# FFN of a one-core Trainium2 kernel: ScalarE's two groups get a PSUM bank each, VectorE's six groups share two in place of three

## Chip, core and metric

The kernel runs on one core of a Trainium2 chip. The metric is the time on the device in microseconds (us); the median of several executions is compared.

## What is computed

Four layers on x of 2 x 512 tokens by 512 channels, all in float32 accuracy: a gated FFN whose silu outputs are pruned to the larger half of each row (`attn_a`), a gated FFN with weights quantised in groups of 128 input channels (`ffn`), an attention layer of 32 heads (`attn_b`), and `ffn` again with the same weights. The change lies in `ffn`:

```python
def dequantize(imatrix, scales, zeros, group_size, out_dtype):
    rs = jnp.repeat(scales, group_size, axis=0)
    rz = jnp.repeat(zeros, group_size, axis=0)
    return ((imatrix.astype(rs.dtype) - rz.astype(rs.dtype)) * rs).astype(out_dtype)
...
gate = jax.nn.silu(jnp.dot(x, gate_proj))   # gate_proj, up_proj: 512 x 1792
up = jnp.dot(x, up_proj)
return jnp.dot(gate * up, down_proj)        # down_proj: 1792 x 512
...
x = x + _L0_attn_a_ref(_layernorm(x, axis=-1), ...)
x = x + _L0_ffn_ref(_layernorm(x, axis=-1), ...)
x = x + _L0_attn_b_ref(_layernorm(x, axis=-1), ...)
x = x + _L0_ffn_ref(_layernorm(x, axis=-1), ...)
```

## The kernel before, in words

Each engine has its own program, written out by hand, and they wait for each other on semaphores that count finished instructions. Tokens are taken in two chunks of 512, so `ffn` runs four times: `ffn_chunk(0, 0)`, `(0, 1)`, `(1, 0)`, `(1, 1)`, called chunks 0 to 3 here.

A chunk goes through 14 blocks of 128 inner channels (`FB`). Activations are held as a float16 high and low part. The weight codes (integer minus zero point) are exact in float16, so one product with one quantisation group is two matmuls of 128x128 by 128x512 into one PSUM bank (`group`, the matmul of L1590). The scale differs by quantisation group, so the four groups of the inner sum aren't accumulated in PSUM: each gets its own bank, and is scaled as it leaves it. Group 0 of gate and of up go to ScalarE (`evict`, L756: scaled copy to `gate_sum` or `up_sum`). Groups 1 to 3 go to VectorE (`add_gate`, L1180, and `add_up`, L1191: times scale, plus the sum so far). G1 here is gate's group 1, U3 is up's group 3; G0 and U0 are ScalarE's.

When G3 is in, ScalarE takes the silu (L761), VectorE multiplies with the up sum (`ffn_product`, L1197), ScalarE makes the high half (L765), GpSimd the low half (L542), and TensorE takes the block through the down projection, `down` (L1439 to L1441): four steps of three matmuls, which accumulate in banks 0 to 3 over the whole chunk. Those steps come two blocks later. TensorE's order in turn n is

```python
for n in range(FB + 1):
    for k, (early, late) in enumerate(((0, "U2"), ("G1", "U3"), (1, "G2"), ("U1", "G3"))):
```

with a down step of block n-2 after each pair; U2 and U3 belong to block n-1, and 0 and 1 are G0 and U0 (`for_act`). `dve_turn` numbers VectorE's groups in that order, G1, G2, U1, G3 of block 0 first, then U2, G1, U3, G2, U1, G3 in each turn. VectorE evicts in the same order, with the product after U3. The banks:

- ScalarE's groups all use bank 4. Each waits until the one before is evicted.
- VectorE's groups 1, 2, 3 use banks 6, 5, 7, for gate and for up. In the order of the turns that is a rotation over three banks: a group waits for the eviction of the one three turns before.

Between G3 of a turn and U2 of the next, VectorE also does other work (`between`). In chunk 0 it is the last pair of the pruning stage of the layer before (`last_pair`: step, mask, largest, finish, verify, prune) and the statistics of a layernorm; in chunks 1 and 2 statistics and scaling of the next layernorm; in chunk 3 nothing. In chunk 1 GpSimd also splits the attention weights in two halves (`attn_part`), after its low half in each turn. In the last turn, `drain` puts the transposes of the next stage into banks that have come free.

Of the kernel before, what the change touches and what calls it, by code (L numbers as in the profile page):

```python
# [16 lines left out]
ACT = mybir.ActivationFunctionType  # L17
# [28 lines left out]
def hybrid_layers(nc, x_in, w_gate_t, w_up_t, w_down_t, qkvw, qkvb, ow, ob,  # L46
# [3 lines left out]
    TILES = TOK // P  # L50
# [6 lines left out]
    FB = IF // P  # L57
# [29 lines left out]
    with ctx:  # L87
# [63 lines left out]
        at = 2 * FB * H  # L151
# [161 lines left out]
            return t if t < 5 else 8 + 4 * (t - 5)  # L313

        def ln_bank(i, j):
            return {0: (3, 4, 5, 0), 1: (1, 2, 3, 4), 3: (0, 1, 2, 3)}.get(i, (4, 6, 5, 7))[j]

        def ln_tiles(i):
            return (1, 2, 0, 3) if i == 2 * CHUNKS else range(CH)
# [23 lines left out]
        def dve_turn(n, what):  # L343

            if n == 0:
                return ("G1", "G2", "U1", "G3").index(what)
            if n == FB:
                return 4 + 6 * (FB - 1) + ("U2", "U3").index(what)
            return 4 + 6 * (n - 1) + ("U2", "G1", "U3", "G2", "U1", "G3").index(what)

        def gate_scale(g, ib):
            return scales[:, g * FB + ib:g * FB + ib + 1]

        def up_scale(g, ib):
            return scales[:, SG + g * FB + ib:SG + g * FB + ib + 1]
# [289 lines left out]
        def _(act):  # L645
# [107 lines left out]
            def evict(m, b, k, ib):  # L753

                act.wait_ge(act_full, 2 * m + k + 1)
                act.activation((gate_sum, up_sum)[k][b], ps[:, 4, :], ACT.Copy,  # L756
                               scale=(gate_scale, up_scale)[k](0, ib)).then_inc(act_evicted, 1)

            def silu(d0, ib, b):
# [90 lines left out]
        def _(dve):  # L850
# [322 lines left out]
            def add_gate(d0, n, g):  # L1173

                dve.wait_ge(dve_full, d0 + dve_turn(n, f"G{g}") + 1)
                if g == 1:
                    dve.wait_ge(act_evicted, 2 * (d0 // 6) + 2 * n + 1)
                else:
                    dve.wait_ge(dve_evicted, d0 + dve_turn(n, f"G{g - 1}") + 1)
                dve.scalar_tensor_tensor(gate_sum[n % 2], ps[:, (6, 5, 7)[g - 1], :], gate_scale(g, n),  # L1180
                                         gate_sum[n % 2], ALU.mult, ALU.add).then_inc(dve_evicted, 1)

            def add_up(d0, n, g):

                at = n if g == 1 else n + 1
                dve.wait_ge(dve_full, d0 + dve_turn(at, f"U{g}") + 1)
                if g == 1:
                    dve.wait_ge(act_evicted, 2 * (d0 // 6) + 2 * n + 2)
                else:
                    dve.wait_ge(dve_evicted, d0 + dve_turn(at if g == 3 else n, f"U{g - 1}") + 1)  # L1190
                dve.scalar_tensor_tensor(up_sum[n % 2], ps[:, (6, 5, 7)[g - 1], :], up_scale(g, n),  # L1191
                                         up_sum[n % 2], ALU.mult, ALU.add).then_inc(dve_evicted, 1)

            def ffn_product(m0, d0, n):
# [241 lines left out]
        def _(pe):  # L1436
# [147 lines left out]
            def ffn_chunk(f, c, drain=lambda k: None):  # L1584
# [3 lines left out]
                def group(w, bank, g, ib, full):  # L1588
                    for part in range(2):
                        mm = pe.matmul(ps[:, bank, :], w[:, g, ib * P:(ib + 1) * P], x_in[part][:, g, :],  # L1590
                                       start=part == 0, stop=part == 1)
                    mm.then_inc(full, 1)

                def for_act(ib, k):

                    if 2 * ib + k >= 1:
                        pe.wait_ge(act_evicted, 2 * (m0 + ib) + k)
                    group((fg, fu)[k], 4, 0, ib, act_full)

                def for_dve(n, what):  # L1600

                    turn = dve_turn(n, what)
                    if turn >= 2:
                        pe.wait_ge(dve_evicted, d0 + (turn - 1 if turn == D_CHUNK - 1 else max(1, turn - 2)))
                    g = int(what[1])
                    group(fg if what[0] == "G" else fu, (6, 5, 7)[g - 1], g,
                          n - 1 if what in ("U2", "U3") else n, dve_full)

                def down(ib, j):
# [37 lines left out]
                for n in range(FB + 1):  # L1647
                    for k, (early, late) in enumerate(((0, "U2"), ("G1", "U3"), (1, "G2"), ("U1", "G3"))):
                        if n < FB:
                            if early in (0, 1):  # L1650
                                for_act(n, early)
                            else:
                                if f == 0 and c == 0 and n == 0 and early == "U1":
                                    pe.wait_ge(da_added, TILES - 2)
                                for_dve(n, early)
                        if 1 <= n <= FB if k < 2 else n < FB:
                            for_dve(n, late)
                        if n >= 2:
                            down(n - 2, k)
                        if n == FB and k >= 2:  # L1660
                            if k == 2:
                                pe.wait_ge(act_evicted, 2 * (m0 + FB))
                            else:
                                pe.wait_ge(dve_evicted, d0 + dve_turn(FB - 1, "U1") + 1)
                            drain(k - 2)
                pe.wait_ge(dve_evicted, d0 + D_CHUNK)
                drain(2)
# [186 lines left out]
```

## Time and profile before

| | us |
|---|---|
| median of 3 runs | 846.89 |
| lowest, highest | 845.48, 847.25 |
| the profiled execution: its time | 848.42 |
| the profiled execution: its span, from first to last instruction | 846.6 |
| mean granted TensorE clock in it | 0.987 |

The profile is one execution. Times in it are us from its first instruction. A matmul's recorded end is a model of the pipelined engine, so one takes 0.38 us on the record while the next starts 0.216 us after it; start times are the firmer ones. "Idle before" is the engine's recorded idle time ahead of an instruction, and the name behind the arrow is what ended it.

### The profile page before, as it was taken

How to read it: one execution, taken by the hardware profiler on the slowest of the kernel's cores; microseconds unless marked ns; L12 is line 12 of the kernel's file. 1: busy time of each engine (PE TensorE's matmuls, PEld its weight loads, DVE VectorE, ACT ScalarE, POOL GpSimd, SP SyncE). 2: the span in 40 equal slices, each digit the busy share in tenths (PEclk: the TensorE clock that was granted, in tenths of full speed). 3: DMA queues.
4: the chain of work that ended last, by engine and by line, in shares of the span. 5: the costliest groups of instructions: out<-in, count | busy, mean ns of one | idle time of the engine just before them, and what ended most of it. 6: DMA issues, size and time to landing. Idle time of an engine off the chain costs nothing.

```text
span 846.6 us, 11812 instructions
## 1 busy us (share of the span) xinstructions
PE 797.0 (94%) x4073; PEld 330.1 (39%) x4073; DVE 691.9 (82%) x1201; ACT 429.9 (51%) x588; POOL 440.7 (52%) x648
## 2 busy tenths in 40 slices
PE   8999999988899969999999999998999899999997
PEld 4545554543334524444533211111123344444443
DVE  7786746759999768898857799998998789878875
ACT  6786556465334224443302488885873544444442
POOL 0387877965676207766664948944802221223211
PEclk9999999999999989999999999998999999999999
DMA  9755543331222050000170103214533000000001
GB/s 366 228 150 153 159 144 107 107 105 38 57 58 55 1 223 1 1 1 1 38 112 2 36 17 64 61 30 52 47 27 29 0 1 1 1 26 26 1 1 50
DMA packets 49337, 54.54 MB, mean 64 GB/s; under 512 B 11660, under 2 KB 40316, under 8 KB 49276
## 3 DMA queue, kind: packets, MB, share of 16 engines
q1 hardware_dynamic: 41980, 47.86, 20.7%
q0 software_dynamic: 7296, 5.91, 4.2%
q8 instruction: 32, 0.52, 0.3%
q14 instruction: 29, 0.24, 0.1%
HBM read 41.02 MB, written 2.10 MB: 51 GB/s over the span
## 4 chain that ended last, share of the span: by engine, by line
PE 59%; DVE 24%; ACT 6%; issue 4%; POOL 4%; DMA 2%; SPq 0%; DVEq 0%; ACTq 0%
PE ps L1590 16%; DVE work L1340 13%; PE ps L1439 12%; PE ps L1441 11%; PE ps L1440 11%; ACT work L667 3%; PE ps L1752 3%; DMA x<-in_x 2%; PE ps L1725 2%; DVE wa L1180 2%; DVE wa L1191 2%; POOL work L542 1%; POOL wa L563 1%; PE ps L1537 1%; DVE work L948 1%
## 5 line engine op out<-in xcount | busy, mean ns | idle before, releaser
L1590 PE MATMUL ps<-work,wf 128*128 128x512 f16 x896 | 233.2, 384 | 11.2 <-ACT wa L756 3.8
L542 POOL TENSOR_TENSOR work<-work 128x512 f16<-128x512 f32 x56 | 64.9, 1159 | 218.0 <-ACT work L765 218.0
L1340 DVE TENSOR_REDUCE work<-ps 128x1 f16<-128x512 f32 x256 | 159.4, 682 | 11.0 <-PE ps L1725 10.7
L818 ACT ACTIVATE wa<-ps 128x1024 f32<-128x1024 f32 x128 | 126.6, 1025 | 50.9 <-PE ps L1738 50.9
L1180 DVE SCALAR_TENSOR_TENSOR wa<-ps,work,wa 128x512 f32<-128x512 f32 x168 | 125.1, 745 | 23.0 <-PE ps L1590 15.8
L1191 DVE SCALAR_TENSOR_TENSOR wa<-ps,work,wa 128x512 f32<-128x512 f32 x168 | 125.3, 746 | 14.2 <-PE ps L1590 7.7
L1590 PEld LDWEIGHTS ps<-work,wf 128*128 128x128 f16 x896 | 85.6, 99 | 126.4 <-ACT wa L756 8.6
L756 ACT ACTIVATE wa<-ps,work 128x512 f32<-128x512 f32 x112 | 76.1, 679 | 99.5 <-PE ps L1590 99.5
L1439 PE MATMUL ps<-wa,work 128*128 128x512 f16 (+1 forms) x328 | 120.8, 368 | 3.7 <-DVE work L1051 2.0
L1441 PE MATMUL ps<-wa,work 128*128 128x512 f16 (+1 forms) x328 | 120.8, 368 | 0.0
L1440 PE MATMUL ps<-wa,work 128*128 128x512 f16 (+1 forms) x328 | 120.7, 368 | 0.0
L1439 PE MATMUL ps<-wf,work 128*128 128x512 f16 x208 | 79.0, 380 | 6.0 <-POOL work L542 5.3
L1725 PE MATMUL ps<-work 48*128 48x512 f16 x224 | 70.5, 390 | 10.9 <-DVE work L1340 8.2
L1441 PE MATMUL ps<-wf,work 128*128 128x512 f16 x208 | 78.8, 379 | 0.0
L1440 PE MATMUL ps<-wf,work 128*128 128x512 f16 x208 | 78.8, 379 | 0.0
L761 ACT ACTIVATE work<-wa 128x512 f32<-128x512 f32 x56 | 35.3, 630 | 79.9 <-DVE wa L1180 79.8
L667 ACT ACTIVATE work<-work,cur 128x1376 f16<-128x1376 f32 x48 | 68.8, 1435 | 6.3 <-DVE cur L939 3.3
L515 POOL TENSOR_TENSOR work<-work 128x256 int32<-128x256 int32 x56 | 48.7, 869 | 43.1 <-DMA work<-in_gate_w 36.6
L1738 PE MATMUL ps<-work 49*128 49x512 f16 x224 | 58.3, 387 | 0.5 <-ACT wa L818 0.5
L1725 PEld LDWEIGHTS ps<-work 48*128 48x128 f16 x224 | 16.5, 93 | 99.1 <-DVE work L1340 88.8
L765 ACT ACTIVATE work<-work 128x512 f16<-128x512 f32 x56 | 35.3, 630 | 29.8 <-DVE work L1197 27.8
L1439 PEld LDWEIGHTS ps<-wa,work 128*128 128x128 f16 x328 | 32.2, 98 | 39.3 <-DVE work L1051 2.4
(153 smaller groups left out, 1193.5 us busy)
## 6 DMA issues: line engine op xcount, KB each, us to landing
work<-in_gate_z SPq DMA_DIRECT2D x28, 128.0 KB, 2.9
work<-in_gate_w SPq DMA_DIRECT2D x28, 128.0 KB, 3.1
work<-in_up_z SPq DMA_DIRECT2D x28, 128.0 KB, 2.9
work<-in_up_w SPq DMA_DIRECT2D x28, 128.0 KB, 3.0
work<-in_down_z SPq DMA_DIRECT2D x28, 128.0 KB, 3.0
work<-in_down_w SPq DMA_DIRECT2D x28, 128.0 KB, 2.2
work<-in_down_s SPq DMA_DIRECT2D x28, 128.0 KB, 2.9
work<-in_qkvw SPq DMA_DIRECT2D x1, 3072.0 KB, 10.1
```

The lines of the kernel that those rows point to most:

```text
L542: pool.tensor_tensor(h_t[b][1], h_f[b], h_t[b][0], ALU.subtract).then_inc(hf_lo, 1)
L667: act.activation(scratch16[:, j, :], v_abs[n % 2][:, j, :], ACT.Sign, scale=-1.0, bias=cur[:, j:j + 1], accum_out=signs[:, j:j + 1]).then_ ...
L756: act.activation((gate_sum, up_sum)[k][b], ps[:, 4, :], ACT.Copy, scale=(gate_scale, up_scale)[k](0, ib)).then_inc(act_evicted, 1)
L818: act.activation(probs[kb % PB][:, t % 2, :, :], ps[:, 3 + t % 2 * 2:5 + t % 2 * 2, :], ACT.Exp, scale=HD ** -0.5).then_inc(exp_done, 1)
L1180: dve.scalar_tensor_tensor(gate_sum[n % 2], ps[:, (6, 5, 7)[g - 1], :], gate_scale(g, n), gate_sum[n % 2], ALU.mult, ALU.add).then_inc(dve ...
L1191: dve.scalar_tensor_tensor(up_sum[n % 2], ps[:, (6, 5, 7)[g - 1], :], up_scale(g, n), up_sum[n % 2], ALU.mult, ALU.add).then_inc(dve_evict ...
L1340: dve.tensor_reduce(maxima[:, p % 2, at:at + 1], ps[:, r % 3, :], AX, ALU.max).then_inc(max_done, 1)
L1439: pe.matmul(dst, st[0], mv[0], start=first, stop=False)
L1440: pe.matmul(dst, st[0], mv[1], start=False, stop=False)
L1441: return pe.matmul(dst, st[1], mv[0], start=False, stop=last)
L1590: mm = pe.matmul(ps[:, bank, :], w[:, g, ib * P:(ib + 1) * P], x_in[part][:, g, :], start=part == 0, stop=part == 1)
L1725: pe.matmul(ps[:, r % 3, :], stack_of(0, slot, 1)[rows, 0, qt * P:(qt + 1) * P], stack_of(1, slot, 1)[rows, 0, :], start=True, stop=True). ...
```

## The change

ScalarE's gate groups stay in bank 4, its up groups move to bank 7, and each waits for the eviction of the last group in its own bank. VectorE's groups take banks 6 and 5 in turn (`dve_bank`), and each waits for the eviction two turns before. The waits and the order of banks at the chunk's end, and the wait for the last residuals of the first layer ahead of the first use of bank 7, follow.

```diff
         def ln_bank(i, j):
-            return {0: (3, 4, 5, 0), 1: (1, 2, 3, 4), 3: (0, 1, 2, 3)}.get(i, (4, 6, 5, 7))[j]
+            return {0: (3, 4, 5, 0), 1: (1, 2, 3, 4), 3: (0, 1, 2, 3)}.get(i, (4, 7, 6, 5))[j]
...
+        def dve_bank(n, what):
+            return (6, 5)[dve_turn(n, what) % 2]
...
             def evict(m, b, k, ib):
-                act.activation((gate_sum, up_sum)[k][b], ps[:, 4, :], ACT.Copy,
+                act.activation((gate_sum, up_sum)[k][b], ps[:, (4, 7)[k], :], ACT.Copy,
...
             def add_gate(d0, n, g):
-                dve.scalar_tensor_tensor(gate_sum[n % 2], ps[:, (6, 5, 7)[g - 1], :], gate_scale(g, n),
+                dve.scalar_tensor_tensor(gate_sum[n % 2], ps[:, dve_bank(n, f"G{g}"), :], gate_scale(g, n),
...
             def add_up(d0, n, g):
-                dve.scalar_tensor_tensor(up_sum[n % 2], ps[:, (6, 5, 7)[g - 1], :], up_scale(g, n),
+                dve.scalar_tensor_tensor(up_sum[n % 2], ps[:, dve_bank(at, f"U{g}"), :], up_scale(g, n),
...
                 def for_act(ib, k):
-                    if 2 * ib + k >= 1:
-                        pe.wait_ge(act_evicted, 2 * (m0 + ib) + k)
-                    group((fg, fu)[k], 4, 0, ib, act_full)
+                    if ib >= 1:
+                        pe.wait_ge(act_evicted, 2 * (m0 + ib) + k - 1)
+                    if f == 0 and c == 0 and ib == 0 and k == 1:
+                        pe.wait_ge(da_added, TILES - 2)
+                    group((fg, fu)[k], (4, 7)[k], 0, ib, act_full)
 
                 def for_dve(n, what):
                     turn = dve_turn(n, what)
                     if turn >= 2:
-                        pe.wait_ge(dve_evicted, d0 + (turn - 1 if turn == D_CHUNK - 1 else max(1, turn - 2)))
+                        pe.wait_ge(dve_evicted, d0 + turn - 1)
                     g = int(what[1])
-                    group(fg if what[0] == "G" else fu, (6, 5, 7)[g - 1], g,
+                    group(fg if what[0] == "G" else fu, dve_bank(n, what), g,
                           n - 1 if what in ("U2", "U3") else n, dve_full)
...
-                                if f == 0 and c == 0 and n == 0 and early == "U1":
-                                    pe.wait_ge(da_added, TILES - 2)
                                 for_dve(n, early)
...
                             else:
-                                pe.wait_ge(dve_evicted, d0 + dve_turn(FB - 1, "U1") + 1)
+                                pe.wait_ge(dve_evicted, d0 + D_CHUNK - (1 if f == 0 and c == 0 else 2))
                             drain(k - 2)
```

## Rows read from the trace of the kernel before

**Rows 1.** The page: its first line, and the group of the changed matmuls.

```profile
span 846.6 us, 11812 instructions
...
L1590 PE MATMUL ps<-work,wf 128*128 128x512 f16 x896 | 233.2, 384 | 11.2 <-ACT wa L756 3.8
```

**Rows 2.** Busy time by stage, chunks 0 and 3: length, busy us of PE, PEld, DVE, ACT, POOL.

```profile
185.80:277.20 91.40, 85.20 (x372) 34.98 (x373) 85.17 (x139) 40.28 (x63) 55.89 (x76) 0.98 0.20 50
...
752.40:835.90 83.50, 81.32 (x374) 35.75 (x372) 67.20 (x96) 36.78 (x59) 20.07 (x17) 1.00 0.04 13
```

**Rows 3.** Timeline of TensorE, a turn of chunk 3: start, length, instructions merged.

```profile
775.33 1.03 PE L1590 MATMUL ps<-work,wf 128*128 128x512 f16 x4
...
776.84 1.03 PE L1590 MATMUL ps<-work,wf 128*128 128x512 f16 x4
...
778.35 1.03 PE L1590 MATMUL ps<-work,wf 128*128 128x512 f16 x4
```

**Rows 4.** VectorE's groups by line in chunk 0 from 199.2 to 278.

```profile
L1191 DVE SCALAR_TENSOR_TENSOR wa<-ps,work,wa 128x512 f32<-128x512 f32 x38 | 28.2, 743 | 1.1 <-PE ps L1590 0.7
```

**Rows 5.** Timeline of VectorE in chunk 0: G3 of block 5, then U2 to G3.

```profile
223.06 0.74 DVE L1180 SCALAR_TENSOR_TENSOR wa<-ps,work,wa 128x512 f32<-128x512 f32 x1
...
226.75 0.75 DVE L1191 SCALAR_TENSOR_TENSOR wa<-ps,work,wa 128x512 f32<-128x512 f32 x1
...
228.08 0.74 DVE L1191 SCALAR_TENSOR_TENSOR wa<-ps,work,wa 128x512 f32<-128x512 f32 x1
...
230.20 0.74 DVE L1191 SCALAR_TENSOR_TENSOR wa<-ps,work,wa 128x512 f32<-128x512 f32 x1
230.86 0.74 DVE L1180 SCALAR_TENSOR_TENSOR wa<-ps,work,wa 128x512 f32<-128x512 f32 x1
```

**Rows 6.** The same in chunk 0: U2 of block 1, G3 and U2 of block 13.

```profile
199.24 0.75 DVE L1191 SCALAR_TENSOR_TENSOR wa<-ps,work,wa 128x512 f32<-128x512 f32 x1
...
275.21 0.74 DVE L1180 SCALAR_TENSOR_TENSOR wa<-ps,work,wa 128x512 f32<-128x512 f32 x1
...
277.09 0.75 DVE L1191 SCALAR_TENSOR_TENSOR wa<-ps,work,wa 128x512 f32<-128x512 f32 x1
```

**Rows 7.** Timeline of all engines at the head of chunk 3; in brackets idle time, releaser.

```profile
758.29 2.55 PE L1590 MATMUL ps<-work,wf 128*128 128x512 f16 x10 [0.63 <-ACT wa L756]
...
760.47 0.74 DVE L1180 SCALAR_TENSOR_TENSOR wa<-ps,work,wa 128x512 f32<-128x512 f32 x1
...
761.27 0.60 PE L1590 MATMUL ps<-work,wf 128*128 128x512 f16 x2 [0.43 <-DVE wa L1180]
...
762.60 0.38 PE L1439 MATMUL ps<-wf,work 128*128 128x512 f16 x1 [0.72 <-POOL work L542]
```

**Rows 8.** Timeline of VectorE in the turn of rows 3: U2, G1, G2.

```profile
774.88 0.75 DVE L1191 SCALAR_TENSOR_TENSOR wa<-ps,work,wa 128x512 f32<-128x512 f32 x1 [0.53 <-PE ps L1590]
775.96 0.75 DVE L1180 SCALAR_TENSOR_TENSOR wa<-ps,work,wa 128x512 f32<-128x512 f32 x1 [0.33 <-PE ps L1590]
...
778.09 0.75 DVE L1180 SCALAR_TENSOR_TENSOR wa<-ps,work,wa 128x512 f32<-128x512 f32 x1
```

**Rows 9.** VectorE, G3 and next U2: chunk 1's block 10, chunk 2's block 7.

```profile
372.38 0.74 DVE L1180 SCALAR_TENSOR_TENSOR wa<-ps,work,wa 128x512 f32<-128x512 f32 x1
...
374.17 0.75 DVE L1191 SCALAR_TENSOR_TENSOR wa<-ps,work,wa 128x512 f32<-128x512 f32 x1
...
708.22 0.74 DVE L1180 SCALAR_TENSOR_TENSOR wa<-ps,work,wa 128x512 f32<-128x512 f32 x1
...
709.89 0.75 DVE L1191 SCALAR_TENSOR_TENSOR wa<-ps,work,wa 128x512 f32<-128x512 f32 x1
```

**Rows 10.** Timeline of TensorE in chunk 1: the last down step that waits for GpSimd.

```profile
349.26 0.39 PE L1439 MATMUL ps<-wf,work 128*128 128x512 f16 x1 [0.25 <-POOL work L542]
```

**Rows 11.** Busy time ahead of chunk 0 and in it; the third-last column is the clock.

```profile
183.40:185.80 2.40, 0.05 (x2) 0.05 (x2) 2.28 (x4) 0.72 (x2) 1.90 (x4) 1.00 0.60 144
187.10:190.50 3.40, 3.35 (x8) 1.20 (x9) 2.07 (x3) 2.28 (x4) 0.00 (x0) 0.50 0.14 27
```

## The prediction

> **What bounds the kernel now.** I read the page first (span, and the group of the changed matmuls), then the busy time by stage, then the timelines of TensorE and VectorE in the four FFN chunks, and last the clock. I number the chunks 0 to 3 and the blocks of a chunk 0 to 13. A block has a gate and an up group for ScalarE (G0, U0) and six for VectorE: G1, G2, U1, G3 in its own turn, U2 and U3 at the head of the next. TensorE's order in a full turn is G0, U2, down, G1, U3, down, U0, G2, down, U1, G3, down.
>
> The line of the changed groups holds 896 matmuls, and all its idle time is 11.2 us, of which waits for ScalarE's evictions are 3.8 [rows 1]. So little can be won. The stage table shows TensorE busy for nearly the whole of chunk 3, and VectorE for only four fifths of it; in chunk 0 VectorE is busy 85.17 of 91.40 us, as much as TensorE [rows 2]. These are two different regimes.
>
> In chunks 2 and 3 TensorE sets the pace. A pair of groups starts every 1.51 us (775.33, 776.84, 778.35), one group takes 0.43 (its two matmuls 0.216 apart: 1.03 for four is three such steps and 0.38), a down step 0.65, a turn four pairs, 6.04 [rows 3]. In chunk 0 VectorE also does the top-k work of the last pair and a layernorm between G3 and U2 of each turn, and it sets the pace: of 38 U evictions only 1.1 us is spent idle before them [rows 4]. There a turn is 4.85 us (U2 at 226.75 to G3's end at 231.60) plus the gap L that this other work fills: 2.95 at most (223.80 to 226.75) [rows 5], 1.14 at least (275.95 to 277.09) [rows 6]. From block 1's U2 at 199.24 to block 13's at 277.09 [rows 6] are 77.85 us and twelve turns; less twelve times 4.85 that leaves 19.6 for twelve gaps, 1.6 on the mean.
>
> **The change: waits given up.** U0 no longer waits for G0's eviction, nor G0 for the last U0's. In the steady turns they never did. They bind in the first two or three blocks of a chunk, where there are no down steps yet: in chunk 3 block 1's U0 starts after 0.63 us of recorded idle, 0.80 against the regular start [rows 7]. That time isn't won. VectorE has six evictions of some 0.67 for each of these short blocks, and it runs without a pause from there; the first down step at 762.60 waits for GpSimd's low half of block 0 [rows 7], which hangs on VectorE's product. Following VectorE's queue, G2's eviction of block 0 starts earlier, and all that follows gains 0.1 us. I take 0.1 a chunk; nothing, and the whole 3.8 us over all chunks, are the bounds.
>
> **The change: waits tightened.** VectorE's banks alternate, so a group waits for the eviction two turns back, not three. After a release a group starts 0.06 later (the eviction that starts at 760.47 and lasts 0.74 ends at 761.21, the group starts at 761.27) [rows 7]. Queued behind such a wait are TensorE's down steps and all later groups.
>
> Steady turn. G3 waits for G2's eviction. G1 starts at 775.33 [rows 3]; G2's eviction starts at 778.09 because the evictions of G1 and U3 and the product stand ahead of it, and ends at 778.84, 3.51 after G1's start [rows 8]; with 0.06 that is 3.57. G3's own place is 778.78, 3.45 after G1. So G3 comes 0.12 late at most, 0.11 by finer reading, in every turn. Nothing gives it back: TensorE has no slack in these turns, and what VectorE waits for is again TensorE. U3 waits for U2's eviction (774.88 and 0.75 make 775.63 [rows 8], plus 0.06; its own place is 775.76): no cost, unless other work holds U2's eviction. Twelve turns by 0.11 make 1.3 less 0.1 at the head, **1.2 for chunk 3**. In chunk 2 the layernorm's work is hidden in the gap except in block 7, where the gap is 0.93 (708.96 to 709.89) [rows 9]; that costs 0.2 by the formula below. **1.4 for chunk 2.** If a wait that ends so near to the regular start is hidden by the weight load running ahead, it is 0; if each held group also runs 0.02 longer, it is 1.6.
>
> Turn with VectorE late. Let U3 start at T, released by U2's eviction. U1 starts at T + 2.59 (0.43, 0.65, 0.43, 0.43, 0.65; 775.76 to 778.35) [rows 3], its eviction 0.63 after that (as G1: 775.33 to 775.96) [rows 3, 8]. G3's eviction starts 0.66 later and lasts 0.74 [rows 5], then comes L, then U2's eviction of 0.75, and 0.06 later the next U3. The loop is 2.59 + 0.63 + 0.66 + 0.74 + L + 0.75 + 0.06 = 5.43 + L. It is the longer one wherever L is over 0.7; before, a turn took the larger of 6.04 and 4.85 + L. The reason is plain: with three banks U3 and G2 were computed while VectorE was on the other work, and with two TensorE stands before U3 through all of L, so U1 comes late for VectorE too. In chunk 0 all twelve gaps are over 1.1, and each turn loses 5.43 − 4.85 = 0.58. Twelve times 0.58 is 7.0; G3 of block 1 adds 0.1: **7.1 for chunk 0**. Lower bound: only the hand-over of a bank counts, 0.06 + 0.63 + 0.75 = 1.44 for two evictions against 1.33 (226.75 to 228.08) [rows 5], 0.11 twice a turn, 2.8 in all. Upper bound 8.3, if the last U3 too had to wait for U2.
>
> Chunk 1. Up to block 7 the down steps wait for GpSimd, which is splitting the attention weights (the last such wait ends at 349.26) [rows 10]; its work doesn't grow, so 0.11 a turn is swallowed there. Blocks 7 to 10 have gaps of 1.02 on the mean of the four; the last is 1.05 (373.12 to 374.17) [rows 9]. Four turns of 5.43 + 1.02 against 6.04 lose 1.6; three later turns 0.3. **1.9 for chunk 1.**
>
> Moved waits. The wait for the residual of tile 6 now stands ahead of U0, two groups sooner; VectorE made that residual before the low halves that the chunk waits for anyway. The transposes of the next layernorm go to banks 7, 6, 5 in another order; the second one waits for G3's eviction, as U3 ahead of it does already. Both 0.
>
> **The clock.** In chunk 0 TensorE's idle time now comes in one piece before U3, L + 5.43 − 6.04: 2.3 us in block 5, 1.5 or less elsewhere. Before chunk 0 TensorE did almost nothing for 2.4 us (0.05 busy from 183.40), and then ran at 0.50 of its clock, the 1.2 GHz level, from 187.10 to 190.50 [rows 11]. A half-clock stretch that long doubles some six groups and down steps, 1.3 us, if they lie on the path from U3 to U1. Block 5's pause is like that one. I add half, **0.65**; 0 and 4 such stretches are the bounds.
>
> The Trainium skill, "TensorE: Matmul & The Clock Gate", section "A second HAM failure mode: psum-queue depth-cycling", tells of a kernel whose short pauses between groups while it cycled through PSUM banks made the clock go back and forth; by it chunk 0 would be hit in many blocks. This trace doesn't show that for pauses of a microsecond: its chunk 0 had several and kept the full clock after 190.5.
>
> **Sum.** 7.1 + 1.9 + 1.4 + 1.2 + 0.65 = 12.3. The profiled execution took 848.42, so 860.7; the median of the runs shown is 1.5 lower, and I forecast 859.2.
>
> **Rivals.**
> Clock falls often (0.16): the pauses of 1.5 us in blocks 1, 3, 7 and 8 also end in half clock. Four more stretches of 1.3 at most less what VectorE's lateness hides, some 3.5: 862.5. Against it: waits of about 1 us in chunk 0 before left the clock alone.
> The steady wait is hidden (0.14): a release 0.05 after the regular start costs nothing. Chunks 1 to 3 keep only the gap terms: 2.7 less, 856.5.
> Faster (0.04): the waits for ScalarE are the ones that count, and two banks suffice for VectorE. It decides if an eviction is done 3.39 us or less after G1's start in place of 3.51, and U3 isn't held in chunk 0: 3.8 less than before, 843. Against it speaks what the two timelines show of VectorE's queue [rows 5, 8].
> The Trainium skill, "Perfetto Trace Analysis", section "Matmuls", asks that groups rotate through banks so that an eviction overlaps the next group's matmuls; two banks satisfy the wording, and by it alone this rival would hold.
> No effect (0.02): TensorE's queue is never held by VectorE's evictions; but the trace has such waits already [rows 7]. Some other slower course 0.04, my forecast 0.60.
>
> **Range and chances.** Low end: chunk 0 at 4 instead of 7.1 with the rest as forecast, or the hidden steady wait with a short clock term, 855. High end: the clock rival with 1 us more, 863.5. Under 0.2% (1.7 us) a run of this kernel can't be told from no change. Faster 0.04, same 0.02, slower 0.94.
>
> **What would show it.** The four chunks last 91.4, 85.8, 83.5, 83.5 now and should last 99.1, 87.7, 84.9, 84.7. The changed groups' idle time should double, to some 22 us, with VectorE as releaser and ScalarE gone from the list. In chunk 0 VectorE should show idle time waiting for matmuls, 0.1 before U3 and 0.4 before U1 in each turn; in chunk 3 G3 should start 3.57 after G1. If chunk 0 grows by less than 4 us, or if chunk 3 keeps 83.5, the loop or the hand-over is wrong. A stretch at 0.5 in chunk 0 would confirm the clock term.

## The result, and the profile after

The changed kernel takes 855.9 us (median of four runs, 855.37 to 857.64), the kernel before, on the same chip, 847.07 (848.79 at most). The ratio is 1.0111, with an interval from 1.0093 to 1.0128: slower, by 9 us. The forecast was 859.2 with a range from 855.0 to 863.5; the direction and the range held, but the loss was forecast as 12.3 us and is 8.8 by the medians and 9.2 by the spans (846.6 to 855.8). In the profile after, the changed matmuls have moved from L1590 to L1593, VectorE's evictions from L1180 and L1191 to L1183 and L1194.

The page of the changed kernel, its first line and the group of the changed matmuls, which answer to [rows 1]:

```profile
span 855.8 us, 11811 instructions
...
L1593 PE MATMUL ps<-work,wf 128*128 128x512 f16 x896 | 239.8, 383 | 22.8 <-DVE wa L1194 11.0
```

Idle time before these matmuls has gone from 11.2 to 22.8 us, and the main releaser is now VectorE's U eviction in place of ScalarE. The four FFN chunks of the changed kernel by stage (columns as in [rows 2]):

```profile
186.50:281.40 94.90, 83.36 (x372) 34.52 (x373) 84.88 (x139) 38.98 (x63) 56.12 (x76) 1.00 0.18 46
310.50:398.70 88.20, 85.40 (x373) 34.77 (x374) 76.25 (x125) 34.38 (x55) 53.22 (x61) 0.98 0.08 33
668.50:753.70 85.20, 83.08 (x372) 34.10 (x373) 73.56 (x120) 37.82 (x60) 20.00 (x17) 1.00 0.00 1
759.70:845.20 85.50, 83.16 (x374) 34.55 (x372) 67.74 (x97) 36.66 (x59) 20.00 (x17) 1.00 0.04 13
```

In chunk 0 VectorE's busy time is what it was (84.88 for 85.17), but the chunk is 3.4 us longer: both engines now have pauses. In the tables below a chunk runs from the start of its first changed matmul to the end of its last:

| us | chunk 0 | chunk 1 | chunk 2 | chunk 3 |
|---|---|---|---|---|
| before | 91.40 | 85.77 | 83.45 | 83.45 |
| forecast growth | 7.1 (+0.65 clock) | 1.9 | 1.4 | 1.2 |
| after | 94.81 | 88.05 | 85.14 | 85.37 |
| measured growth | 3.4 | 2.3 | 1.7 | 1.9 |

The growths sum to 9.3, the whole difference, so nothing outside the chunks matters. First the loop of chunk 0. TensorE's timeline of the changed kernel, one turn in block 3 to 4, from U3 to the next U3 (only starts of groups and the first matmuls after a pause are copied):

```profile
214.01 0.60 PE L1593 MATMUL ps<-work,wf 128*128 128x512 f16 x2 [0.93 <-DVE wa L1194]
...
215.10 1.03 PE L1593 MATMUL ps<-work,wf 128*128 128x512 f16 x4
...
216.61 1.03 PE L1593 MATMUL ps<-work,wf 128*128 128x512 f16 x4
...
218.12 1.03 PE L1593 MATMUL ps<-work,wf 128*128 128x512 f16 x4
...
219.63 0.59 PE L1593 MATMUL ps<-work,wf 128*128 128x512 f16 x2
...
221.00 0.61 PE L1593 MATMUL ps<-work,wf 128*128 128x512 f16 x2 [0.77 <-DVE wa L1194]
```

VectorE's timeline of the same turn. First comes `mask`'s pass over 128x1376, the longest single operation of the top-k work (called the scan below), which ends the gap before; then U2 and G1, and after the cut U1, G3, `largest`'s pass (MAX8) and the next U2:

```profile
211.43 1.74 DVE L951 SCALAR_TENSOR_TENSOR work<-work,cur 128x1376 f32<-128x1376 f32 x1
213.20 0.75 DVE L1194 SCALAR_TENSOR_TENSOR wa<-ps,work,wa 128x512 f32<-128x512 f32 x1
213.87 0.74 DVE L1183 SCALAR_TENSOR_TENSOR wa<-ps,work,wa 128x512 f32<-128x512 f32 x1
...
217.25 0.75 DVE L1194 SCALAR_TENSOR_TENSOR wa<-ps,work,wa 128x512 f32<-128x512 f32 x1 [0.33 <-PE ps L1593]
217.91 0.74 DVE L1183 SCALAR_TENSOR_TENSOR wa<-ps,work,wa 128x512 f32<-128x512 f32 x1
218.57 1.58 DVE L955 MAX8 top<-work 128x8 f32<-128x1376 f32 x1
220.19 0.75 DVE L1194 SCALAR_TENSOR_TENSOR wa<-ps,work,wa 128x512 f32<-128x512 f32 x1
```

The turn takes 221.00 − 214.01 = 6.99 us. The gap L from G3's end (218.65) to U2's start (220.19) is 1.54, and 5.43 + 1.54 = 6.97. TensorE ends its work before the pause and stands while VectorE is on `largest`; then U1 comes late for VectorE too (0.33 idle before 217.25). From U2 to U2, a turn less its gap is 5.44 or 5.45 in every one of the twelve turns, and 4.85 in the kernel before (4.93 in two of them). So the loop is as forecast, 0.60 a turn for 0.58. What is off is the sum of the twelve gaps: 19.5 us before, 16.5 after. That needs the experiments.

In chunk 3 the held group can be seen in the length of one merged row. TensorE's timeline of the changed kernel, the first down step behind it last:

```profile
782.97 1.03 PE L1593 MATMUL ps<-work,wf 128*128 128x512 f16 x4
...
784.49 1.03 PE L1593 MATMUL ps<-work,wf 128*128 128x512 f16 x4
...
786.00 1.15 PE L1593 MATMUL ps<-work,wf 128*128 128x512 f16 x4
786.98 0.38 PE L1442 MATMUL ps<-wf,work 128*128 128x512 f16 x1
```

The same down step in the kernel before, in the turn of [rows 3]:

```profile
779.21 0.38 PE L1439 MATMUL ps<-wf,work 128*128 128x512 f16 x1
```

The pair U1, G3 takes 1.15 where the others (and [rows 3]) take 1.03. In the unmerged times G3 starts 3.57 after G1's 782.97, as forecast, 0.11 late. The down step comes 4.01 after G1 (782.97 to 786.98), for 3.88 before (775.33 to 779.21); in finer times the difference is 0.124. So a steady turn costs 0.12: 0.11 is the wait, and 0.01 is the held group itself, whose second matmul starts 0.225 after its first in place of 0.216.

### The profile page after: what moved, and what is told of

It is laid out like the page before. It is cut to its first block, busy times and chain, and to the rows that moved or that the text cites. A ratio compares the mean times of both kernels' runs of the same rounds, so it can differ in the third digit from the quotient of the medians.

```text
span 855.8 us, 11811 instructions
## 1 busy us (share of the span) xinstructions
PE 799.0 (93%) x4073; PEld 325.1 (38%) x4073; DVE 694.8 (81%) x1201; ACT 427.6 (50%) x588; POOL 440.2 (51%) x648
## 4 chain that ended last, share of the span: by engine, by line
PE 65%; DVE 24%; ACT 6%; issue 3%; DMA 2%; SPq 0%; DVEq 0%; ACTq 0%
PE ps L1593 20%; DVE work L1343 13%; PE ps L1442 12%; PE ps L1444 12%; PE ps L1443 12%; ACT work L670 3%; PE ps L1755 3%; DVE wa L1183 2%; DMA x<-in_x 2%; PE ps L1728 2%; DVE wa L1194 2%; ACT wa L759 1%; PE ps L1451 1%; PE ps L1540 1%; PE ps L1741 1%
## 5 line engine op out<-in xcount | busy, mean ns | idle before, releaser
L1593 PE MATMUL ps<-work,wf 128*128 128x512 f16 x896 | 239.8, 383 | 22.8 <-DVE wa L1194 11.0
L1343 DVE TENSOR_REDUCE work<-ps 128x1 f16<-128x512 f32 x256 | 159.5, 683 | 10.4 <-PE ps L1728 10.1
L1194 DVE SCALAR_TENSOR_TENSOR wa<-ps,work,wa 128x512 f32<-128x512 f32 x168 | 125.7, 748 | 23.5 <-PE ps L1593 17.0
L1183 DVE SCALAR_TENSOR_TENSOR wa<-ps,work,wa 128x512 f32<-128x512 f32 x168 | 125.4, 747 | 20.6 <-PE ps L1593 11.5
L1593 PEld LDWEIGHTS ps<-work,wf 128*128 128x128 f16 x896 | 79.9, 98 | 150.2 <-DVE wa L1183 35.5
L518 POOL TENSOR_TENSOR work<-work 128x256 int32<-128x256 int32 x56 | 45.8, 818 | 40.8 <-DMA work<-in_gate_w 34.9
L1728 PEld LDWEIGHTS ps<-work 48*128 48x128 f16 x224 | 16.5, 93 | 98.7 <-DVE work L1343 88.5
L403 POOL DMA_DIRECT2D work<-work x96 | 46.7, 496 | 0.0
```

Source lines behind the costliest of these rows:

```text
L1183: dve.scalar_tensor_tensor(gate_sum[n % 2], ps[:, dve_bank(n, f"G{g}"), :], gate_scale(g, n), gate_sum[n % 2], ALU.mult, ALU.add).then_inc ...
L1194: dve.scalar_tensor_tensor(up_sum[n % 2], ps[:, dve_bank(at, f"U{g}"), :], up_scale(g, n), up_sum[n % 2], ALU.mult, ALU.add).then_inc(dve_ ...
L1343: dve.tensor_reduce(maxima[:, p % 2, at:at + 1], ps[:, r % 3, :], AX, ALU.max).then_inc(max_done, 1)
L1728: pe.matmul(ps[:, r % 3, :], stack_of(0, slot, 1)[rows, 0, qt * P:(qt + 1) * P], stack_of(1, slot, 1)[rows, 0, :], start=True, stop=True). ...
```

## The experiments

All are edits of the kernel before or of the changed one; "before" names the first. Each is compared with the kernel before on the same chip. Growth of the chunks, and VectorE's gaps in blocks 2 to 13 of chunk 0, summed:

| us | chunk 0 | chunk 1 | chunk 2 | chunk 3 | gaps |
|---|---|---|---|---|---|
| before | 91.40 | 85.77 | 83.45 | 83.45 | 19.5 |
| after | 94.81 | 88.05 | 85.14 | 85.37 | 16.5 |
| e1 every wait tight, banks as before | 95.35 | 88.13 | 85.31 | 85.54 | 16.5 |
| e2 only U3's wait | 95.34 | 87.45 | 83.99 | 83.45 | 16.5 |
| e3 only G3's wait | 92.32 | 87.51 | 85.20 | 85.55 | 18.1 |
| e4 three conversions sooner | 91.80 | 85.87 | 83.46 | 83.45 | 17.7 |
| e5 little GpSimd work, before | 88.07 | 85.43 | 83.45 | 83.44 | 14.6 |
| e6 the same, changed | 94.28 | 88.26 | 85.14 | 85.37 | 14.6 |
| e7 GpSimd work placed by hand, before | 95.08 | 85.75 | 83.45 | 83.45 | 18.1 |
| e8 the same, changed | 96.99 | 88.10 | 85.15 | 85.37 | 16.1 |
| e9 GpSimd gives way, before | 90.27 | 86.06 | 83.46 | 83.45 | 17.4 |
| e10 the same, changed | 97.16 | 87.58 | 85.14 | 85.37 | 17.4 |
| e11 e9 and attention parts spread | 90.66 | 84.88 | 83.46 | 83.44 | 17.4 |
| e12 parts spread alone, changed | 94.83 | 87.54 | 85.15 | 85.37 | 16.5 |

**e1, the wait alone.** The banks stay as they were; only VectorE's groups wait as the changed kernel's do.

```
-  pe.wait_ge(dve_evicted, d0 + (turn - 1 if turn == D_CHUNK - 1 else max(1, turn - 2)))
+  pe.wait_ge(dve_evicted, d0 + turn - 1)
```

> The kernel before with its banks (ScalarE 4, VectorE 6, 5, 7), but each VectorE group waits for the eviction two turns before, as if there were two banks. Theory (all of the loss is that wait, ScalarE's second bank is worth next to nothing): the time of the changed kernel within 0.5 us, so about 8.5 to 9.5 us over before; chunk lengths near 95, 88, 85, 85. Rival (the new bank order itself or the sharing of banks between engines costs something): half of the loss or less.

Measured: 857.85 us, ratio 1.0127 (1.0106 to 1.0147), span 855.8. The whole loss is there without a bank moved. By the medians it is 10.4 us, more than the 8.5 to 9.5 expected. The changed kernel is better than e1 by 0.5, 0.1, 0.2 and 0.2 us in the four chunks: that, some 1.0 us between these two traces, is all that ScalarE's second bank brings.

**e2 and e3, one of the two waits.** In e2 the tight wait holds only for U3, in e3 only for G3 (shown: the number that the wait of e2 adds to `d0`):

```
-  turn - 1 if turn == D_CHUNK - 1 else max(1, turn - 2)
+  turn - 1 if turn == D_CHUNK - 1 or what == "U3" else max(1, turn - 2)
```

> The kernel before, but only the U3 groups wait for the eviction two turns before (U2's). Theory (in turns with VectorE late the loop goes through U3): chunk 0 grows by about 3 us as in the changed kernel, chunk 1 by 0.5 to 1 from its four long gaps, chunks 2 and 3 by 0.2 or less; 3.5 to 5 us over before in all. Rival (the hand-over of a bank at G3 makes the loss everywhere): under 1 us in all.

> The kernel before, but only the G3 groups wait for the eviction two turns before (G2's). Theory: 0.11 us in each turn in which TensorE sets the pace, so chunk 3 and chunk 2 grow by 1.3 to 1.9 each; in chunk 0, where VectorE is late, one hand-over of 0.11 a turn, 1.3; in chunk 1 about 1; 5 to 6 us over before in all. Rival (a wait that ends 0.05 after the regular start is hidden): chunks 2 and 3 unchanged.

Measured: e2 853.91, 1.0067 (1.0044 to 1.0090); e3 854.36, 1.0082 (1.0063 to 1.0101). U3's wait alone makes chunk 0's stretch from block 1's U2 to block 13's 81.90 us, the changed kernel's 81.89 (77.85 before), and leaves chunk 3 at 83.45 to the hundredth. G3's wait alone gives all of chunk 3's loss (83.45 to 85.55) and of chunk 2's. The turn less its gap is 5.45 in e2, as in the changed kernel, and 4.99 in six turns of e3, for 4.85 before: U3's wait makes the long loop. In chunks 0 and 3 the two regimes are as forecast. In chunks 1 and 2 they aren't apart: U3's wait alone costs 1.7 and 0.5 us there, G3's 1.7 and 1.8, and both together (e1) 2.4 and 1.9, less than their sum. So both kernels lost more than expected, e2 6.5 us for 3.5 to 5 and e3 6.9 for 5 to 6. The gaps are 16.5 in e2 too, and 18.1 in e3: they shrink when the turns get longer. So they aren't a property of VectorE's work alone.

**e4, three conversions sooner.** What differs in the gaps? GpSimd converts one part of the down weights in each block of chunk 0. With `LATE = FB - 3` in place of `FB`, three are done ahead of the chunk and blocks 11 to 13 have none.

> The kernel before, but GpSimd converts 3 more of the 28 pieces of down weights ahead of chunk 0's first low half (it waits 10 us there), 11 in place of 14 inside chunk 0. Theory (VectorE's small operations in blocks 11 to 13 are held up by GpSimd's conversions): their gaps in those blocks fall from 1.14 to 0.6, and chunk 0's end comes 0 to 1.2 us sooner. If instead the conversions don't touch VectorE, the gaps stay at 1.14 and the time is the same. If the three pieces aren't loaded in time, GpSimd's first low half comes late and chunk 0 grows.

Measured: 847.11, 0.9996 (0.9983 to 1.0008): no gain. The last three gaps fell all the same, from 1.14 to 0.49, 0.60 and 0.49, and the twelve turns are 0.8 us shorter; but the chunk's head, up to block 1's U2, is 0.7 longer and its end, behind block 13's U2, 0.6. VectorE's timeline of e4, the layernorm's step between G3 and U2 of block 13:

```profile
276.88 0.15 DVE L863 SCALAR_TENSOR_TENSOR newton<-rstd 128x2 f32<-128x2 f32 x1
```

In the kernel before the same step takes 0.70. Three rows of its VectorE timeline: the top-k scan in block 3, that step, and a product of chunk 3 that the next part comes back to:

```profile
210.39 2.14 DVE L948 SCALAR_TENSOR_TENSOR work<-work,cur 128x1376 f32<-128x1376 f32 x1
...
275.87 0.70 DVE L863 SCALAR_TENSOR_TENSOR newton<-rstd 128x2 f32<-128x2 f32 x1
...
814.09 0.69 DVE L1197 SCALAR_TENSOR_TENSOR work<-wa,work 128x512 f32<-128x512 f32 x1 [0.46 <-DVE wa L1191]
```

So GpSimd's work stretches VectorE's. Of the kernel before, GpSimd's timeline around 210.39:

```profile
210.35 0.73 POOL L525 TENSOR_TENSOR work<-work 128x256 int32<-128x256 int32 x1
211.17 1.63 POOL L527 TENSOR_SCALAR work<-work 128x256 f32<-128x256 int32 x1
```

**e5 and e6, the GpSimd work all but taken away,** in the kernel before (e5) and in the changed one (e6). The 14 conversions of chunk 0 work on 8 of 256 columns, and the rest of those down weights is zero, so part of the computation is left out.

```
+  n = CW if c < N_D - LATE else 8
+  hi, lo = hi[:, 0:n], lo[:, 0:n]
```

> The kernel before, with the work of GpSimd's 14 conversions inside chunk 0 left out but for 8 of 256 columns each (the down weights of the last seven blocks are cleared instead, ahead of the chunk). Theory (GpSimd's conversions hold up VectorE's other work, by 0.4 to 0.7 us for each operation they meet): the twelve gaps of chunk 0 fall from 19.6 to 14 to 15.5 in all, and VectorE sets the pace in fewer turns, so chunk 0 shrinks by 2 to 3.5 us. Rival (the gaps differ for another reason, such as waits between VectorE's own small operations): gaps as before, 19.6.

> The changed kernel with the same conversions left out. Theory (the loop costs 0.58 a turn and only the shrinking gaps hid part of it): gaps of 14 to 15.5 like its partner, and between the two partners the stretch from block 1's U2 to block 13's differs by 5 to 7 us, more than the 4.0 between the two full kernels. Rival (the loop costs only some 0.3 a turn): a difference of 3 to 4.

Measured: e5 844.13, 0.9974 (0.9953 to 0.9995); e6 854.46, 1.0078 (1.0060 to 1.0096). VectorE's scan in e5:

```profile
210.24 1.65 DVE L954 SCALAR_TENSOR_TENSOR work<-work,cur 128x1376 f32<-128x1376 f32 x1
```

The gaps are now the same in both, 14.6 us, and this is the clean test of the loop: from U2 to U2 e6 takes 80.03 against 12 × 5.43 + 14.6 = 79.8, e5 74.45 against 12 × 4.85 + 14.6 = 72.8 (nine turns of e5 are 4.85 + L; the first is 0.5 longer, and in the last two, with their short gaps, TensorE sets the pace). With equal gaps the change costs 80.03 − 74.45 = 5.6 us in twelve turns, and less than 7.0 because of those three turns. The trace of e6 is of its longest run, 861.82 us: there chunk 0 starts some 5 us later than in the other traces and runs at half clock for its first 5.3 us, and its twelve turns at full clock. In the real pair it costs 4.0, since the gaps shrink by 3.0.

**e7 and e8, the conversion put beside TensorE-paced work.** GpSimd starts a conversion when U2 is evicted, and does its last two operations after the product, ahead of the low half:

```
+  if turn is not None:
+      pool.wait_ge(dve_evicted, dve_turn(turn, "U2") + 1)
...
+  if turn is not None:
+      pool.wait_ge(hf_ready, turn)
```

> The kernel before, all work kept, but GpSimd starts each conversion of chunk 0 only when U2 of the turn is evicted (VectorE's other work is over by then), and does the last two of its five operations after the block's product, ahead of the low half. Theory: the gaps fall to about 15, the product is held up by 0.3 in some turns, the low half comes 0.4 later; chunk 0 shrinks by 1 to 3 us and the time by as much. Rival (the low half's delay reaches TensorE): the gain is gone or turned into a loss of up to 3 us.

> The changed kernel with the same placing of the conversions. Theory: a turn is 5.43 us plus the gap, so every tenth by which a gap shrinks comes out of the time: gaps from 16.5 to about 15, chunk 0 shorter by 1 to 1.5. If the conversions delay the low halves by more than TensorE's slack, no gain.

Measured: e7 850.93, 1.0035 (1.0022 to 1.0048); e8 859.86, 1.0148 (1.0131 to 1.0165). Both lost, against what was expected: the gaps hardly fell (18.1 and 16.1), and chunk 0 grew by 3.7 and 2.2 us. In e7 most turns have a down step that waits for GpSimd's low half, up to 1.17 us by the record:

```profile
205.86 0.39 PE L1445 MATMUL ps<-wf,work 128*128 128x512 f16 x1 [1.16 <-POOL work L546]
```

In e8 TensorE waits for VectorE as before, but now the product meets the conversion. It takes 0.93 to 1.16 us in place of 0.69, and the turn less its gap is 5.57 to 5.59 in place of 5.45:

```profile
216.38 1.16 DVE L1206 SCALAR_TENSOR_TENSOR work<-wa,work 128x512 f32<-128x512 f32 x1
```

The change's cost is there again, 859.86 − 850.93 = 8.9 us.

**e9 and e10, GpSimd gives way.** One wait only: the conversion starts after G3's eviction, that is, just after VectorE has begun the gap's work.

```
+  if c >= N_D - LATE + 1:
+      pool.wait_ge(dve_evicted, dve_turn(c - N_D + LATE, "G3") + 1)
```

> The kernel before, all work kept; in chunk 0 each of GpSimd's conversions after the first starts only when G3 of its turn is evicted, so that VectorE's other work is under way first; the low half keeps its place ahead of them. Theory (what stretches VectorE's other work is the GpSimd operation in flight when it starts): the long gaps of blocks 3, 5, 7 and 8 fall from 2.10, 2.95, 1.98, 1.98 by 0.3 to 0.7 each, no low half comes later, and the time falls by 1 to 2.5 us. Rival (GpSimd's operations stretch it whenever they overlap, in any order): gaps as before and no gain, or a loss of up to 1 us where a conversion is late.

> The changed kernel with the same start of the conversions. Theory: gaps of blocks 3, 5, 7, 8 fall from 1.69, 2.54, 1.57, 1.57 by 0.1 to 0.4 each, and chunk 0 by the sum, 0.5 to 1 us. Rival: no change.

Measured: e9 845.86 (median of eleven runs), 0.9980 (0.9969 to 0.9990); e10 858.47, 1.0135 (1.0118 to 1.0153). VectorE's timeline of e9, the same scan, and GpSimd's beside it:

```profile
211.08 1.64 DVE L950 SCALAR_TENSOR_TENSOR work<-work,cur 128x1376 f32<-128x1376 f32 x1
```

```profile
211.31 2.00 POOL L527 TENSOR_TENSOR work<-work 128x256 int32<-128x256 int32 x1 [0.23 <-DVE wa L1182]
```

The scan that took 2.14 takes 1.64, and now GpSimd's subtraction pays, 2.00 for 0.73, where nobody waits for it. The gaps of blocks 3, 7 and 8 fell to 1.5 or 1.6 in both kernels. Block 5's is 2.73 in both: 0.2 less than before in e9, where 0.3 to 0.7 was expected, and 0.2 more than after in e10. So e10 has the same 17.4 as e9, 0.9 more than the changed kernel, and chunk 0, expected to shrink by 0.5 to 1, grew by 2.4. Between e9 and e10, with equal gaps, the change costs 12.6 us; that this is near the forecast's 12.3 is chance, as 1.7 of it is the clock (below) and the loop gives 82.6 − 77.0 = 5.6 (e9's first turn is 0.8 longer than 4.85 + L, and some later ones 0.1 to 0.2).

**e11 and e12, the attention weights spread.** In chunk 1 GpSimd splits the attention weights in 16 parts, two a block in blocks 2 to 5 and one in each later one. Here they are dealt over all blocks; e11 also has e9's wait, e12 is the changed kernel with the spreading alone.

```
-  for i in {2: (0, 1), 3: (2, 3), 4: (4, 5), 5: (6, 7)}.get(n, (n + 2,) if 6 <= n < FB else ()):
+  parts = ((0, 1), (2,), (3,), (4, 5), (6,), (7,), (8, 9), (10,), (11,), (12, 13), (14,), (15,))
+  for i in parts[n - 2] if 2 <= n < FB else ():
```

> The kernel before with the later start of the conversions (as in the yield run), and in chunk 1 GpSimd's 16 parts of attention weights spread as 2, 1, 1 over the blocks in place of 2 in each of blocks 2 to 5 and 1 from block 6. Theory (in chunk 1 only GpSimd's backlog stops TensorE in blocks 5 to 7): those three waits, 1.15 us, fall to 0.3 or less; chunk 1 shrinks by 0.8 to 1.2, and the time is 2 to 3.5 us under before. Rival (the weights are then late for the attention's projections): chunk 1 shrinks, the stage behind it grows.

> The changed kernel with the attention weights spread in the same way, and the conversions as they were. Theory (in the changed kernel TensorE waits for VectorE's banks in these blocks and GpSimd's backlog isn't the last to come): chunk 1 changes by 0.5 us or less. Rival (GpSimd's backlog still sets the pace up to block 7, as the prediction had it): chunk 1 shrinks by 0.8 or more.

Measured: e11 845.11 (twelve runs), 0.9972 (0.9962 to 0.9983), faster than both kernels, with the lowest ratio of those that leave nothing out (its interval overlaps e9's); e12 856.34, 1.0106 (1.0088 to 1.0125). In TensorE's timeline of e9 three down steps of chunk 1 wait for GpSimd, the first of them

```profile
335.51 0.39 PE L1441 MATMUL ps<-wf,work 128*128 128x512 f16 x1 [0.17 <-POOL work L544]
```

and in e11 one is left, of 0.18 at 365.13, in e12 none. With the parts spread chunk 1 differs by 87.54 − 84.88 = 2.7 us between the two kernels, against 2.3 between after and before. That agrees with GpSimd's backlog swallowing some of the loss, but e11 has e9's wait too, which alone moved chunk 1 by 0.3. In the changed kernel the spreading brought 0.5 us, the most that the theory allowed, and not the 0.8 of the rival in which GpSimd's backlog still sets the pace up to block 7.

## Why the prediction was right in direction and off in size

That the time fell inside the range, 0.9 us above its low end, is partly luck. Chunk 0 and the clock term came out 4.4 us too high together (7.1 and 0.65 against 3.4), chunks 1 to 3 1.4 too low. The prediction's own sign, chunk 0 growing by less than 4 us, says that the loop or the hand-over is wrong. Chunk 0 grew by 3.4, and yet both hold: the sign was drawn with the gaps kept. And the rival with the steady wait hidden, whose 856.5 lies nearest to the time, has the wrong mechanism.

**Waits given up: right, one place mis-sized.** The second bank for ScalarE was priced at 0.1 us a chunk. It gives 0.1 to 0.2 in chunks 1 to 3, and 0.5 in chunk 0 (after against e1; both reach block 1's U2 with full clock, 12.51 and 13.04 us into the chunk). The kernel before reaches it at 13.46. The other 0.4, between before and e1, isn't the bank's; the trace of before has a half-clock stretch there and e1's has none, but no run shows that this is the reason. The whole 3.8 of waits for ScalarE is gone and brought 1.0.

**Steady turn: right.** G3 comes 0.11 late in ten turns of chunk 3, in e3 by itself and in e2 not at all; with the held group's own 0.01 a turn is 0.12 longer. The rival in which this wait is hidden fell. But chunk 3 grew by 1.9, not 1.2. Most of the rest is two turns that don't match the pattern, where G3 comes later: block 10 with 0.46 and block 2 with 0.25. In block 10 VectorE idles 0.46 before its product. VectorE's timeline of the changed kernel, a product and the next eviction in chunk 1, and the product of block 10 in chunk 3:

```profile
337.38 0.97 DVE L1200 SCALAR_TENSOR_TENSOR work<-wa,work 128x512 f32<-128x512 f32 x1
338.27 0.74 DVE L1183 SCALAR_TENSOR_TENSOR wa<-ps,work,wa 128x512 f32<-128x512 f32 x1
...
822.48 0.69 DVE L1200 SCALAR_TENSOR_TENSOR work<-wa,work 128x512 f32<-128x512 f32 x1 [0.46 <-DVE wa L1194]
```

The row at 814.09 of the kernel before has the same pause of 0.46 in the same place; there the third bank hid it, and now it delays G2's eviction and G3 by as much. The 0.7 is 0.35 for block 10, 0.14 for block 2, some 0.13 for the 0.01 a turn, and a smaller gain at the head (block 2's G1 comes 0.04 sooner, for 0.1 forecast). One turn was multiplied by twelve; two of the twelve weren't like it.

**Turn with VectorE late: the loop right, its gaps wrong.** 5.43 + L holds to 0.3 us in twelve turns (after 65.2 + 16.5 = 81.7 against 81.89; e2 the same). U3's wait makes it, as e2 shows. The failed step is "Twelve times 0.58 is 7.0": it kept the gaps at their 19.6, and they fell to 16.5. The term measured 4.0. The runs show why: the gap holds VectorE operations that a GpSimd operation in flight stretches, and with longer turns the two meet otherwise. "In chunk 0 all twelve gaps are over 1.1" failed with it: four are 0.74 to 0.96. GpSimd's timeline of the changed kernel beside the scan at 211.43:

```profile
210.99 0.73 POOL L528 TENSOR_TENSOR work<-work 128x256 int32<-128x256 int32 x1
211.80 1.63 POOL L530 TENSOR_SCALAR work<-work 128x256 f32<-128x256 int32 x1
```

Before, the scan started with 0.69 us of the subtraction still to run (until 211.08) and took 2.14; after, with 0.29 to run, 1.74; alone it takes 1.65. e5 and e6, with little GpSimd work, show equal gaps in both kernels and a loss of 5.6 in the same stretch; e9 and e10 have equal gaps too, 17.4. The row that could have warned was there: the scan's 2.14 and the layernorm step's 0.70 against 0.15 for its like. With the head's 0.95 less, and 0.3 more after block 13's U2, chunk 0 makes 3.4.

The Trainium skill, "SBUF — State Buffer", section "Who interferes with whom", says that a VectorE instruction with two SBUF inputs contends with a GpSimd instruction that reads SBUF, and that the second to come is blocked. An estimate by it, with the durations of these traces: the scan before would end 1.65 after 211.08, 2.34 after its start, and the changed one's would take 1.94. The traces agree in who pays (the scan before, GpSimd in e9) and show somewhat less, 2.14 and 1.74.

**Chunk 1: 2.3 for 1.9, and two misses in it.** By the starts of G3, 1.04 us are lost up to block 4, 0.26 of them come back in blocks 5 to 7, 1.25 are lost in blocks 8 to 11, the four turns with gaps, and 0.25 behind them. Forecast were nothing up to block 7, 1.6 and 0.3. So the four turns with gaps were priced too high. The step that failed is that all of the loss up to block 7 is swallowed: of the steady turns of the kernel before only the three of blocks 5 to 7 have a down step that waits for GpSimd, and there alone something came back. TensorE also runs at half clock for the first 4.32 us of this chunk, for 3.36 before; what that costs isn't shown. And in turns 4 to 6 the way is another than forecast. The product takes 0.97 us beside GpSimd's attention work (row at 337.38), in place of 0.69 to 0.76 before, and the wait passes that on: G3 comes 0.39 late where 0.11 was counted. TensorE's waits for GpSimd are gone, and waits for VectorE stand in their place. The same omission as in chunk 0, with the other sign. TensorE's timeline of the changed kernel shows the wait that this lateness leads to:

```profile
339.06 0.61 PE L1593 MATMUL ps<-work,wf 128*128 128x512 f16 x2 [0.23 <-DVE wa L1183]
```

**Chunk 2: 1.7 for 1.4.** The turn behind block 7's gap is 0.23 longer; the forecast had 0.2 on top of the 0.11. Block 2 again has 0.24 in place of 0.11, and each steady turn is 0.12 longer.

**The clock: not in the changed kernel's trace, but real.** I added 0.65 for one stretch at half clock with a chance of one half. The trace after has none: the pause before block 5's U3 is 1.77 us, and the clock stays at 1.00. In e10 a pause of 1.96 in the same place is followed by a stretch at 0.50, the 1.2 GHz level, of 3.41 us, and its U2-to-U2 stretch takes 84.8 for 12 × 5.43 + 17.4 = 82.6. The turn with the fall takes 7.14 less its gap, in place of 5.45, so the fall costs 1.7 us: 1.35 between U3 and U1 (3.95 for 2.60), as priced, and 0.3 behind U1. In all fourteen traces it is the only fall that begins inside chunk 0 later than 2 us after its start. Even a pause of 2.03 us in e2, early in chunk 0, didn't move the clock. Busy time of that stretch of e2 (third-last column: the clock), and TensorE's row:

```profile
186.00:200.00 14.00, 9.07 (x39) 3.18 (x38) 11.18 (x16) 10.57 (x16) 4.29 (x5) 1.00 0.07 19
```

```profile
192.42 2.76 PE L1590 MATMUL ps<-work,wf 128*128 128x512 f16 x12 [2.03 <-DVE wa L1191]
```

So the rival with four more falls isn't borne out. The prediction read "several" pauses of a microsecond in chunk 0 of the kernel before; its trace has one, 1.02 us before block 5's U3, so that argument was weaker than it sounded.

**Moved waits: 0, right.** Nothing of the difference lies outside the chunks. And of the gaps: the forecast of 0.4 us of idle before U1 was about right (0.29 to 0.33 recorded).

## What to carry to other kernels

When a consumer works in order and has other work between its evictions, a third bank lets the producer run ahead through that work, and two don't. So write the loop from a held group through its eviction back to the next held group, with that other work in it, and compare it with the pace of either engine alone. Then don't carry the gaps over from the trace of before as constants: where VectorE's SBUF work and GpSimd's meet, their durations depend on who starts first, and a change of a few tenths in timing moves them by as much. And look through the turns that don't match the pattern before multiplying one of them.

## What was not expected of the hardware

**The one that starts second pays.** VectorE's scan of 128x1376 takes 1.65 us alone and 2.14 if GpSimd's subtraction started 0.04 before it; GpSimd's subtraction takes 0.73, and 2.00 if the scan started 0.23 before it; its conversion step 1.63 for 0.41 in the same way.

**The clock falls or holds after like pauses.** Of the changed kernel, busy time ahead of chunk 0 and in it, and around block 5's pause (the third-last column is the granted clock):

```profile
184.20:186.50 2.30, 0.01 (x1) 0.00 (x0) 2.26 (x4) 0.70 (x2) 0.00 (x0) 1.00 0.26 53
187.10:190.50 3.40, 2.79 (x13) 0.91 (x11) 2.35 (x4) 3.13 (x5) 0.00 (x0) 1.00 0.01 2
226.80:228.90 2.10, 0.42 (x2) 0.00 (x0) 1.96 (x10) 0.08 (x1) 1.41 (x3) 1.00 0.37 125
229.00:233.00 4.00, 4.00 (x19) 1.84 (x20) 3.52 (x6) 1.21 (x2) 1.00 (x1) 1.00 0.13 33
```

After the same 2.35 us of idle ahead of chunk 0 the kernel before shows 3.41 us at half clock [rows 11], the changed one none. After the same pause six more traces show that stretch (e4, e5, e7 to e9, e11) and five don't (e1 to e3, e10, e12); e6's is unlike them (1.51 us of idle, half clock already before the chunk). The same windows in e10, and TensorE's row there:

```profile
226.40:228.50 2.10, 0.19 (x1) 0.00 (x0) 1.96 (x8) 0.00 (x0) 1.79 (x3) 1.00 0.32 84
229.80:233.10 3.30, 3.30 (x10) 1.22 (x8) 1.59 (x3) 1.21 (x2) 1.15 (x1) 0.50 0.14 29
```

```profile
228.55 0.60 PE L1595 MATMUL ps<-work,wf 128*128 128x512 f16 x2 [1.96 <-DVE wa L1196]
```

What decides between a fall and none stays open; the length of the pause alone doesn't, as e2's 2.03 without a fall against e10's 1.96 with one shows. What the stretch costs at the chunk's head isn't shown either: block 1's U2 comes 12.97 us into the chunk in e5 with the half clock and 13.04 in e1 without, but the two also differ in GpSimd's work.

The Trainium skill, "TensorE: Matmul & The Clock Gate", section "A second HAM failure mode: psum-queue depth-cycling", says that short pauses between groups that cycle through PSUM banks can make the clock go back and forth. These traces don't bear it out in chunk 0: the changed kernel pauses before U3 in eleven turns, 0.20 to 1.77 us, and keeps the full clock, and the one fall after such a pause, in e10, isn't a going back and forth.
